# Loading the weights on ScalarE's DMA queue instead of SyncE's, beside the first load of x

## The chip, the cores and the metric

The kernel runs on one core of one Trainium2 chip. The metric is the device time of one execution in microseconds (us). Before the change three runs took 107.74, 108.19 and 108.18 us, a median of 108.18 us.

## What is computed

A small autoencoder with tied weights, all in float32. `x` is 512 x 10202 (sparse values, held dense), `w` is 10202 x 32 and `b` has 32 elements:

```
h      = sigmoid(x @ w + b)      # 512 x 32
y_pred = sigmoid(h @ w.T)        # 512 x 10202
```

About 21 MB of x are read and about 21 MB of y are written, each once; w is 1.3 MB.

## The kernel before

The host lays the inputs out before the launch: the vocabulary is padded to 10240 and cut into 80 tiles of 128 entries (`TILES`), and `x[half, partition, ...]` holds, for each of the two halves of the batch (`HALVES`, 256 rows each), those tiles with the vocabulary on the partitions. A half of x fills `x_sb`; it comes in two chunks of 40 tiles (`CUTS = [0, 40, 80]`), 5120 KB each, 40,960 contiguous bytes for each partition. `wb` holds w in the same tiles with the bias as one more column: 1280.5 KB, 10,244 bytes for each partition, loaded by one DMA into `wb_sb`.

There are five instruction streams that run side by side and wait for each other's semaphores.

- SyncE (`block.sync`, L81 to L101) issues every DMA of the kernel before. First `wb` (L83, semaphore `w_loaded`), then x of half 0 in two chunks (L89, semaphores `x_loaded[0]` and `x_loaded[1]`). Before it issues a chunk of half 1 into the same buffer, it waits for `x_used` (L87): chunk 0 of half 1 waits until TensorE has used chunk 0 of half 0, chunk 1 until it has used chunk 1. Then it waits for the output rows and issues five stores of y (L96 and L98): two of half 0 (5101 KB each), and of half 1 one of 2048 KB, one of 3053 KB and one of 5101 KB.
- GpSimd (L103 to L115) builds an identity matrix `ident` and a summing matrix `join`, and counts `masks_step` up.
- TensorE (L117 to L157) waits for the masks and for `w_loaded` (L119, L120), turns w by 20 transposes in three groups (L124), and waits until VectorE has copied them to `wT_sb` (L127). Then, for each half: for each of the two chunks it waits for `x_loaded[c]` (L133) and runs 40 tile matmuls (L136, 80 records in the trace, since each is recorded twice); one matmul with `join` adds up the four row groups (L143); after the sigmoid of h, 40 matmuls and as many again for the second 128 rows make the logits (L153).
- VectorE copies the turned w (L163) and the partial sums (L168).
- ScalarE (L170 to L186) counts `logits_free` up by four, waits for the masks, runs one tiny sigmoid into `warm` (L174) which brings its table load, waits for `w_loaded` (L175), and then computes h (L178) and all sigmoids of y (L183). y of half 0 is written to `y_sb`, y of half 1 over the space of x in `x_sb`.

The order of work around the change is the order in which SyncE's DMAs are issued, and the semaphores `w_loaded`, `x_loaded[c]` and `x_used`.

Of the kernel before, what the change touches and what calls it, by code (L numbers as in the profile page):

```python
# [32 lines left out]
def autoencoder(nc, x, wb, y):  # L33
    with ExitStack() as ctx:  # L34
        def sb(name, shape, dt=F32):
            return ctx.enter_context(nc.sbuf_tensor(name, shape, dt))
# [4 lines left out]
        def sem(name):  # L41
            return ctx.enter_context(nc.semaphore(name))
# [5 lines left out]
        wb_sb = sb("wb_sb", [P, TILES * D + 1])  # L48
# [13 lines left out]
        w_loaded = sem("w_loaded")  # L62
# [17 lines left out]

        @block.sync  # L81
        def _(sp):
            sp.dma_start(wb_sb[:, :], wb[:, :]).then_inc(w_loaded, 16)  # L83
            for half in range(HALVES):
                for c in range(CHUNKS):
                    if half > 0:
                        sp.wait_ge(x_used, (half - 1) * CHUNKS + c + 1)  # L87
                    begin, end = CUTS[c] * HB, CUTS[c + 1] * HB
                    sp.dma_start(x_sb[:, begin:end], x[half, :, begin:end]).then_inc(x_loaded[c], 16)  # L89
            stores = 0  # L90
            for half in range(HALVES):
                for b in range(BTILES):
                    for first, last in PIECES[half][b]:
                        begin, end = first * STRIP, min(last * STRIP, VOCAB)

                        sp.wait_ge(logits_free, PAIR_BUFFERS + half * HALF_PAIRS  # L96
                                   + (b * STRIPS + last) * PAIRS)
                        sp.dma_start(y[half, b, :, begin:end],  # L98
                                     y_home[half][:, b, begin:end]).then_inc(y_stored, 16)
                        stores += 1  # L100
            sp.wait_ge(y_stored, 16 * stores)  # L101
# [67 lines left out]

        @block.scalar  # L170
        def _(act):
            act.sem_inc(logits_free, PAIR_BUFFERS)
            act.wait_ge(masks_step, MASK_STEPS)
            nc.scalar.activation(warm[:, :], join[:, 0:1], ACT.Sigmoid)  # L174
            act.wait_ge(w_loaded, 16)  # L175
            for half in range(HALVES):
                act.wait_ge(total_ready, half + 1)  # L177
                nc.scalar.activation(h_sb[:, :], total_ps, ACT.Sigmoid,  # L178
                                     bias=wb_sb[:, TILES * D:TILES * D + 1]).then_inc(h_ready, 1)
                for n in range(HALF_PAIRS):  # L180
                    b, m = n // (STRIPS * PAIRS), n % (STRIPS * PAIRS)
                    act.wait_ge(logits_ready, half * HALF_PAIRS + n + 1)
                    nc.scalar.activation(  # L183
                        y_home[half][:, b, m * PAIR * BANK:(m + 1) * PAIR * BANK],
                        logits_ps[:, n % PAIR_BUFFERS, :, :],
                        ACT.Sigmoid).then_inc(logits_free, 1)  # L186
# [31 lines left out]
```

## Time and profile before

| | us |
|---|---|
| median of three runs | 108.18 (107.74 to 108.19) |
| the profiled execution, its own time | 108.54 |
| its span, from the first to the last instruction | 106.8 |
| TensorE matmul busy | 60.6 (57% of the span) |
| ScalarE busy | 39.3 (37%) |
| DMA: share of the 16 engines' span, queue q1 | 95.3% |
| DMA: mean rate | 405 GB/s |

Busy times of the compute engines overlap each other and the DMA. The 1.74 us between the span and the profiled execution's own time lie around the instructions. The span is divided among the engines by the profile, and the "chain that ended last" goes back from the last instruction to what released it. SPq is SyncE's instruction queue, q1 the hardware DMA queue that SyncE's instructions fill, q8 the queue by which engines fetch their instructions. In a table of windows, the DMA share and GB/s of a window are those of the packets that start in it, each counted with its whole length, so that in a short window a share can be far above 1.

### The profile page before, as it was taken

What the parts mean: (1) busy time and instruction counts of PE and PEld (TensorE: products, weight loads), DVE (VectorE), ACT (ScalarE), POOL (GpSimd) and SP (SyncE); (2) the same over time, 40 slices, a digit from 0 to 9 for tenths busy, and PEclk for the clock granted to TensorE, in tenths of its full rate; (3) what the DMA queues carried; (4) which work ended last, traced back from release to release, by engine and by line L of the source; (5) the groups of instructions that cost most, each with busy time, mean ns of one, the idle gap of its engine ahead of it and who ended that gap; (6) DMA issues with size and microseconds to landing.
All of it is one profiled execution on the core that took longest, in us unless ns stands there. A gap on an engine that the chain in (4) does not pass through costs nothing.

```text
span 106.8 us, 1163 instructions
## 1 busy us (share of the span) xinstructions
PE 60.6 (57%) x504; PEld 27.1 (25%) x504; DVE 3.9 (4%) x5; ACT 39.3 (37%) x44; POOL 2.1 (2%) x11
## 2 busy tenths in 40 slices
PE   0069001991009959999999997799999700000000
PEld 0069000450004524333334654333333100000000
DVE  0007400000000010000000001000000000000000
ACT  4000000000000016999999200499999960000000
POOL 5200000000000000000000000000000000000000
PEclk9999975599755999999999999999999965555555
DMA  3999979997999699988978999899979999999940
GB/s 69 391 522 491 430 307 491 491 491 298 430 491 491 292 445 491 491 368 368 482 321 367 459 428 474 367 459 443 443 334 427 486 427 445 419 443 459 459 183 15
DMA packets 1442, 43.21 MB, mean 405 GB/s; under 512 B 160, under 2 KB 160, under 8 KB 160
## 3 DMA queue, kind: packets, MB, share of 16 engines
q1 hardware_dynamic: 1440, 43.18, 95.3%
q8 instruction: 2, 0.03, 0.1%
HBM read 22.28 MB, written 20.89 MB: 404 GB/s over the span
## 4 chain that ended last, share of the span: by engine, by line
PE 31%; DMA 28%; ACT 18%; ACTq 1%; DVE 1%; SPq 1%; issue 1%
DMA x_sb<-x 28%; ACT x_sb L183 16%; PE logits_ps L153 16%; PE logits_ps L136 14%; PE logits_ps L143 1%; ACT y_sb L183 1%; ACT h_sb L178 1%; ACTq L34 1%; DVE partial_sb L168 1%; SPq L89 0%; SPq L83 0%; ACTq L177 0%
## 5 line engine op out<-in xcount | busy, mean ns | idle before, releaser
L153 PE MATMUL logits_ps<-wT_sb,h_sb 32*128 32x512 f32 x160 | 33.9, 634 | 1.5 <-ACT h_sb L178 1.2
L136 PE MATMUL logits_ps<-x_sb,wb_sb 128*32 128x256 f32 x320 | 20.9, 425 | 15.2 <-DMA x_sb<-x 15.2
L183 ACT ACTIVATE y_sb<-logits_ps 128x1024 f32<-128x1024 f32 x20 | 18.4, 1124 | 1.2 <-PE logits_ps L153 1.2
L183 ACT ACTIVATE x_sb<-logits_ps 128x1024 f32<-128x1024 f32 x20 | 18.4, 1124 | 1.2 <-PE logits_ps L153 1.2
L153 PEld LDWEIGHTS logits_ps<-wT_sb,h_sb 32*128 32x128 f32 x160 | 11.5, 183 | 23.1 <-ACT x_sb L183 10.3
L136 PEld LDWEIGHTS logits_ps<-x_sb,wb_sb 128*32 128x32 f32 x320 | 10.8, 122 | 25.4 <-DMA x_sb<-x 16.1
L178 ACT ACTIVATE h_sb<-logits_ps,wb_sb 128x256 f32<-128x256 f32 x2 | 0.9, 474 | 43.3 <-PE logits_ps L143 43.3
L124 PE MATMUL logits_ps<-ident,wb_sb 128*128 128x128 f32 x20 | 4.5, 422 | 6.3 <-DMA wb_sb<-wb 6.3
L124 PEld LDWEIGHTS logits_ps<-ident,wb_sb 128*128 128x128 f32 x20 | 4.1, 227 | 6.3 <-issue 6.3
L163 DVE COPY wT_sb<-logits_ps 128x1024 f32<-128x1024 f32 (+1 forms) x3 | 3.0, 1043 | 8.8 <-PE logits_ps L124 8.8
L168 DVE COPY partial_sb<-logits_ps 128x256 f32<-128x256 f32 x2 | 0.9, 426 | 53.6 <-PE logits_ps L136 53.6
L143 PE MATMUL logits_ps<-partial_sb,join 128*128 128x256 f32 x4 | 1.4, 431 | 1.1 <-DVE partial_sb L168 1.1
L174 ACT ACT_TABLE_LOAD x1 | 1.3, 1283 | 0.8 <-PEq L212 0.8
L113 POOL TENSOR_SCALAR_AFFINE_SELECT join<-join 128x128 f32<-128x128 f32 x4 | 1.2, 310 | 0.6
L143 PEld LDWEIGHTS logits_ps<-partial_sb,join 128*128 128x128 f32 x4 | 0.6, 188 | 2.1 <-DVE partial_sb L168 2.1
L174 ACT ACTIVATE warm<-join 128x1 f32<-128x1 f32 x1 | 0.2, 203 | 1.4 <-POOL join L113 1.4
L108 POOL TENSOR_SCALAR_AFFINE_SELECT ident<-ident 128x128 f32<-128x128 f32 x1 | 0.3, 294 | 0.2 <-POOL join L106 0.2
L105 POOL MEMSET ident<- 128x128 f32 x1 | 0.2, 206 | 0.3 <-POOLq L212 0.3
L106 POOL MEMSET join<- 128x128 f32 x1 | 0.2, 205 | 0.0
L212 POOL MEMSET const-float32-0.0<- 128x1 f32 x1 | 0.1, 99 | 0.2 <-issue 0.2
L212 POOL MEMSET const-bfloat16-1.0<- 128x1 bf16 x1 | 0.1, 102 | 0.0
L212 POOL MEMSET const-uint8-127<- 128x1 uint8 x1 | 0.1, 102 | 0.0
(1 smaller groups left out, 0.1 us busy)
## 6 DMA issues: line engine op xcount, KB each, us to landing
x_sb<-x SPq DMA_DIRECT2D x4, 5120.0 KB, 19.7
y<-y_sb SPq DMA_DIRECT2D x2, 5101.0 KB, 21.1
y<-x_sb SPq DMA_DIRECT2D x1, 5101.0 KB, 19.2
y<-x_sb SPq DMA_DIRECT2D x1, 3053.0 KB, 16.2
y<-x_sb SPq DMA_DIRECT2D x1, 2048.0 KB, 14.4
wb_sb<-wb SPq DMA_DIRECT2D x1, 1280.5 KB, 5.4
```

Source lines behind the costliest of these rows:

```text
L34: with ExitStack() as ctx:
L113: pool.affine_select(out=join_v, in_=join_v, compare_op=ALU.not_equal, fill=1.0, base=-g * D, pattern=[[0, GROUPS], [-1, D]], channel_mult ...
L124: turn = nc.tensor.transpose(logits_ps[:, bank // PAIR, bank % PAIR, at:at + P], wb_sb[:, k * P:(k + 1) * P], ident[:, :])
L136: step = nc.tensor.matmul(partial_ps[g * D:(g + 1) * D, :], wb_sb[:, t * D:(t + 1) * D], x_sb[:, t * HB:(t + 1) * HB], start=t < GROUPS, s ...
L143: nc.tensor.matmul(total_ps, join[:, :], partial_sb[:, :], start=True, stop=True).then_inc(total_ready, 1)
L153: step = nc.tensor.matmul(logits_ps[:, n % PAIR_BUFFERS, i, :], h_sb[rows, b * P:(b + 1) * P], wT_sb[rows, j * BANK:(j + 1) * BANK], start ...
L163: nc.vector.tensor_copy(wT_sb[:, first * BANK:last * BANK].rearrange("p (i f) -> p i f", f=BANK), logits_ps[:, first // PAIR, 0:last - fir ...
L168: nc.vector.tensor_copy(partial_sb[:, :], partial_ps).then_inc(partial_copied, 1)
L174: nc.scalar.activation(warm[:, :], join[:, 0:1], ACT.Sigmoid)
L178: nc.scalar.activation(h_sb[:, :], total_ps, ACT.Sigmoid, bias=wb_sb[:, TILES * D:TILES * D + 1]).then_inc(h_ready, 1)
L183: nc.scalar.activation(y_home[half][:, b, m * PAIR * BANK:(m + 1) * PAIR * BANK], logits_ps[:, n % PAIR_BUFFERS, :, :], ACT.Sigmoid).then_ ...
L212: nc = bacc.Bacc("TRN2", target_bir_lowering=False, num_devices=1)
```

## The change

The one DMA that loads w and the bias leaves SyncE's stream, where it was the first, and becomes the first instruction of ScalarE's stream. It has the same source, destination and semaphore. SyncE's first DMA is now chunk 0 of x.

```diff
         @block.sync
         def _(sp):
-            sp.dma_start(wb_sb[:, :], wb[:, :]).then_inc(w_loaded, 16)
             for half in range(HALVES):
                 for c in range(CHUNKS):
                     if half > 0:
@@
         @block.scalar
         def _(act):
+            act.dma_start(wb_sb[:, :], wb[:, :]).then_inc(w_loaded, 16)
             act.sem_inc(logits_free, PAIR_BUFFERS)
             act.wait_ge(masks_step, MASK_STEPS)
             nc.scalar.activation(warm[:, :], join[:, 0:1], ACT.Sigmoid)
```

## Rows read from the trace of the kernel before

**Rows 1.** The page, part 3: DMA packets, and the queues with their share of 16 engines

```profile
DMA packets 1442, 43.21 MB, mean 405 GB/s; under 512 B 160, under 2 KB 160, under 8 KB 160
q1 hardware_dynamic: 1440, 43.18, 95.3%
q8 instruction: 2, 0.03, 0.1%
```

**Rows 2.** The chain that ended last, in order of time: start us, us, what

```profile
1.65 30.30 DMA x_sb<-x
...
57.01 8.82 PE logits_ps L136 x160
```

**Rows 3.** The timeline, 0 to 30 us: start us, us, engine, line, operation [idle before <-releaser]

```profile
0.74 0.38 SPq L83 DMA_DIRECT2D wb_sb<-wb  x1
0.80 1.28 ACT L174 ACT_TABLE_LOAD   x1 [0.80 <-PEq L212]
...
1.17 23.56 SPq L89 DMA_DIRECT2D x_sb<-x  x3
...
3.45 0.20 ACT L174 ACTIVATE warm<-join 128x1 f32<-128x1 f32 x1 [1.37 <-POOL join L113]
...
6.31 4.50 PE L124 MATMUL logits_ps<-ident,wb_sb 128*128 128x128 f32 x20 [6.31 <-DMA wb_sb<-wb]
...
10.00 1.82 DVE L163 COPY wT_sb<-logits_ps 128x1024 f32<-128x1024 f32 x2 [0.48 <-PE logits_ps L124]
...
18.32 6.01 PE L136 MATMUL logits_ps<-x_sb,wb_sb 128*32 128x256 f32 x80 [7.51 <-DMA x_sb<-x]
```

**Rows 4.** The page, part 6: DMA issues, KB each, us to landing

```profile
x_sb<-x SPq DMA_DIRECT2D x4, 5120.0 KB, 19.7
...
wb_sb<-wb SPq DMA_DIRECT2D x1, 1280.5 KB, 5.4
```

**Rows 5.** Table of windows, by the DMA packets that start in them: GB/s is last

```profile
core 0: us, PE busy (x) PEld busy (x) DVE busy (x) ACT busy (x) POOL busy (x), PEclk, DMA share, GB/s
...
3.00:3.50 0.50, 0.00 (x0) 0.00 (x0) 0.00 (x0) 0.05 (x1) 0.31 (x1) 1.00 1.16 492
17.50:18.00 0.50, 0.00 (x0) 0.00 (x0) 0.00 (x0) 0.00 (x0) 0.00 (x0) 0.50 3.05 1311
29.60:30.10 0.50, 0.00 (x0) 0.00 (x0) 0.00 (x0) 0.00 (x0) 0.00 (x0) 0.50 3.05 1311
...
103.25:103.50 0.25, 0.00 (x0) 0.00 (x0) 0.00 (x0) 0.00 (x0) 0.00 (x0) 0.50 0.38 163
103.50:104.30 0.80, 0.00 (x0) 0.00 (x0) 0.00 (x0) 0.00 (x0) 0.00 (x0) 0.50 0.00 0
104.30:104.40 0.10, 0.00 (x0) 0.00 (x0) 0.00 (x0) 0.00 (x0) 0.00 (x0) 0.50 0.95 408
```

**Rows 6.** SyncE's timeline: its DMA issues, chunks of half 1, stores of half 1

```profile
24.41 13.99 SPq L89 DMA_DIRECT2D x_sb<-x  x2
...
72.56 15.00 SPq L98 DMA_DIRECT2D y<-x_sb  x3
```

**Rows 7.** Table of windows, by TensorE's granted clock (PEclk); columns as in rows 5

```profile
6.00:10.80 4.80, 4.49 (x20) 4.13 (x20) 2.03 (x2) 0.00 (x0) 0.00 (x0) 1.00 0.95 410
10.80:14.50 3.70, 0.01 (x1) 0.00 (x0) 1.02 (x2) 0.00 (x0) 0.00 (x0) 1.00 0.82 354
14.70:18.30 3.60, 0.00 (x0) 0.00 (x0) 0.00 (x0) 0.00 (x0) 0.00 (x0) 0.50 1.16 501
18.30:21.30 3.00, 2.98 (x28) 1.38 (x32) 0.00 (x0) 0.00 (x0) 0.00 (x0) 0.50 1.01 437
21.50:24.30 2.80, 2.80 (x56) 1.32 (x44) 0.00 (x0) 0.00 (x0) 0.00 (x0) 1.00 1.08 468
```

**Rows 8.** DMA queues in the window 25 to 27 us: packets, MB, share of 16 engines

```profile
q8 instruction: 1, 0.02, 3.0%
```

## Prediction

> **What bounds the kernel now.** I read the DMA queues first. Their packets fill 95.3% of the time of all 16 engines [rows 1], so apart from the first two and the last few microseconds the engines are never out of work. 43.2 MB have to move whatever the order, and the end of the kernel is set by those bytes, as long as no engine runs dry on the way. The chain that ended last says the same of the first stretch: from 1.65 to 31.95 us it is only x's load [rows 2].
>
> Then I read the timeline of the first 30 us for what the moved load decides [rows 3]. w is issued at 0.74 us, and TensorE's transposes start at 6.31, when it has landed. They take 4.50 us, and VectorE's last copy ends at 10.00 + 1.82 = 11.82: from w's landing to a turned w is 5.5 us. TensorE then waits, since chunk 0 of x lands at 18.3. Its 40 tile matmuls take 6.01 us, and at 24.4 SyncE may issue chunk 0 of half 1 [rows 6]. So w has 18.3 - 11.8 = 6.5 us of slack ahead of chunk 0, and behind it lies a second one, which the DMA decides. Chunk 1 keeps the engines busy until about 30.0, and the next load must be in the queue before that.
>
> **How fast the queue works.** In the window from 17.5 to 18.0 us, 1311 GB/s x 0.5 us = 655 KB start, which is 16 packets of 40,960 bytes, one for each engine; 3.05 x 16 x 0.5 us / 16 = 1.5 us each [rows 5]. That is where chunk 1 begins. From 29.6 to 30.1 there are 16 again: 12.1 us for a chunk, eight packets on each engine. In the window at 3.0, 246 KB are 24 packets of w (10,244 bytes), and 1.16 x 16 x 0.5 / 24 = 0.39 us each. Eight of them are 3.1 us. w landed 5.4 us after its issue [rows 4], so 2.3 us are latency. Chunk 0's data ended by 18.0 and its first matmul began at 18.32, so 0.4 us of these are completion, and 1.9 us lie between an issue and an engine at work.
>
> **The change part by part.** (a) SyncE no longer issues w: 0.38 us, and x's first load is issued at 0.74 instead of 1.17. This gains nothing in the sum: the engines begin at the first issue, which stays at 0.74, and w's packets are still owed. If the engines had really waited for x's issue, it would be up to 0.43 us; they had not, as w's packets bridge it.
>
> (b) ScalarE issues w. The row nearest to its cost is SyncE's 0.38 us. Its first instruction begins at 0.80, a table load of 1.28 us; behind it the warm-up waits for the masks until 3.45 [rows 3]. Moved back by 0.38, the table load ends at 2.46, so 0.99 us of cover is left. Without that cover it would still cost nothing, as ScalarE's next work is h, near 39 us. Its wait for `w_loaded` (L175) has nothing behind it until then. If the table load is put ahead of the DMA, w is issued at 2.08, not 0.80, which counts in (c). ScalarE's count of `logits_free` moves by 0.38 us, and TensorE asks for it only after the transposes.
>
> (c) w's landing. Both transfers now wait at each engine, eight packets of 1.5 us and eight of 0.39. No row shows two queues at once, so I bound it. Lower end: w keeps its place in front, 6.3. In between, equal bytes for both: 3.1 us become 6.2, so 9.4. Packets taken in turn, one of each: eight rounds of 1.9 are 15.2 us, just the time that both took before, so w's last packet is either right before or right behind chunk 0's last one; landing 16.8 or 18.3. If x is one packet ahead because ScalarE issues late, 19.8 (18.3 + 1.5). I take 18.3: turns by packets, and SyncE's 0.74 comes ahead of ScalarE's 0.80. Chunk 0 lands at 18.3 at the latest in all of these, as the bytes ahead of it are w's at most.
>
> (d) TensorE. From w's landing L, turned w is at L + 5.5, and the 40 tile matmuls follow. At the high clock they take 8.82 / 2 = 4.4 us (the 160 records of half 1 [rows 2]); the 6.01 us of before had their first 3.0 us at granted clock 0.50 after an idle stretch [rows 7]. Now the transposes run directly ahead of them, longer than those 3.0 us, so I take 4.4; the other bound is 6.0. With L = 18.3, chunk 0 of half 1 is issued at 18.3 + 5.5 + 4.4 = 28.2. It was 24.4: 3.8 us later.
>
> (e) Who feels it. SyncE issues nothing else in that time. The load has to be issued by 30.0 - 1.9 = 28.1, so the engines run dry for 0.1 us. And not every engine sets the end: the last packet of all starts at 104.3 to 104.4, the one before it at 103.25 to 103.5 and none between [rows 5], so one engine is about 1.0 us behind the others. It is already behind at 31.5: the chain's load lands at 31.95, 1.5 us after the 30.4 that 30.0 + 0.4 would give. An instruction fetch of 16 KB, 3.0% x 16 x 2 us = 0.96 us long, ran among its packets [rows 8]. That engine isn't dry until an issue after 29.6, and the others have 1.0 us to give. Cost 0. The later issues have more room: half 1's chunk 1 is issued at 24.41 + 13.99 - 0.33, about 38.1, and its turn comes 12.1 us after 29.6, at 41.7; the last store goes out at 87.2 with 19.2 us left, of which 12.1 + 1.9 + 0.4 are its own. TensorE starts chunk 1 at 31.99 as before, since 28.2 is earlier.
>
> **Sum.** 106.8 + 0 - 0 = 106.8 us of span, 108.54 with what lies around it, against that execution's own 108.54; it lay 0.36 above the median. On the median: 108.2 us.
>
> **A rule weighed.** The DMA share shows the engines at 95.3% [rows 1]. The Trainium skill, "DMA: Bandwidth & Descriptors", section "Rules for kernel authors", says that spreading DMAs over several issuing engines does not help bandwidth, as they run on the same 16 engines; it only saves issue time. By it the most to be gained is the 0.38 us of issue, and by the row nothing. The same page, "Queues, rings and completion order", says that an engine takes turns between queues only at the end of a packet of about 9 to 17 descriptors. By that w's eight pieces go as one block, in front of chunk 0's or behind it.
>
> **Rivals.**
> Late feed (slower): no row shows TensorE's clock after 17 idle us; after 3.8 idle us it was 0.50 [rows 7]. If transposes and copies run 3.1 us at half rate, 1.55 us are lost, and the issue goes out at 29.8. The other engines are dry for 1.7 us, of which 1.0 is slack: +0.7 to 0.8, 109.0 us. w landing at 19.8 gives nearly the same at the high clock, and both together an issue at 31.3, +2.3, 110.4. This decides from an issue later than 29.1. For it: w's 6.5 us of slack are used up. Against: before, the transposes ran at once after 6.3 idle us with granted 1.00.
>
> Early w (no change): equal bytes or w in front gives a landing at 6.3 to 9.4, transposes over by 15 and everything from 18.3 on as before. Cost 0, 108.2 us. For it: nothing here shows that an engine must finish 40 KB of x before it looks at w. w as one block behind chunk 0's, on each engine, is a landing at 18.3 too, with chunk 0 earlier, at 15.2: also 108.2; 0.10 of the 0.40 below is this one.
>
> Gain: the instruction fetch lies in the window that opens 0.6 us after the end of chunk 0's matmuls [rows 8] and, if it is TensorE's, moves with it. Where the issue comes near 29, it falls into the short dry stretch and delays no packet. The slowest engine can gain until the next one sets the end, 1.0 us at most; I put 0.5, and (a)'s 0.4 beside it: 107.6 us.
>
> Not as said: if the two DMAs were serialized with w first, 108.2 us.
>
> **How the numbers follow.** Likeliest outcome, engines fed or dry within the slack: w late with the high clock 0.40, w early 0.23, serialized 0.03: 0.66 in all. Late feed 0.19, gain 0.15. A measurement of this kernel tells about 0.5%, 0.54 us, from no change: faster 0.15, same 0.66, slower 0.19. The range goes down to 107.5, the gain case, and up to 109.4, which holds the late feed of 109.0 and leaves out its worst combination.
>
> **What would show it.** The transposes' start gives L (right if near 18.3; early w if under 10). The issue of half 1's chunk 0 should be at 28.2; a window near 30 to 31 us with no packets in flight, for longer than 1 us, is the late feed. The DMA share should stay near 95%, and the last load's turn near 41.7. I am wrong if the issue comes after 29.1, if packets of the two queues slow each other (over 1.5 and 0.39 us each), or if the slowest engine is another one.

## The result, and the profile after

The changed kernel takes 109.86 us (median of six runs, 109.36 to 110.86) against 108.19 us for the kernel before (six runs, 107.74 to 108.39): ratio 1.0176, 95% interval 1.0143 to 1.0209. It is slower by 1.7 us, where no change was forecast. The profiled execution took 109.88 us with a span of 108.1. Executions more than 1.5% above the fastest one of their kernel count as slow, and the medians and ratios below leave them out.

Part 3 of the page, the DMA queues:

```profile
DMA packets 1442, 43.21 MB, mean 400 GB/s; under 512 B 160, under 2 KB 160, under 8 KB 160
## 3 DMA queue, kind: packets, MB, share of 16 engines
q1 hardware_dynamic: 1296, 41.87, 92.5%
q10 hardware_dynamic: 144, 1.31, 2.9%
q8 instruction: 2, 0.03, 0.1%
```

w now has a queue of its own, q10. The same 43.21 MB move at 400 instead of 405 GB/s; 92.5 + 2.9 is 95.4%, as in [rows 1]. But of a longer span: 0.954 x 108.1 - 0.953 x 106.8 = 1.4 us more with a packet in flight on each engine. So a part of the loss is packets that took longer, not engines without one. Now the timeline of the first 36 us, beside [rows 3]:

```profile
0.73 0.39 ACTq L171 DMA_DIRECT2D wb_sb<-wb  x1
...
1.23 1.28 ACT L174 ACT_TABLE_LOAD   x1 [1.23 <-PEq L212]
...
3.44 0.20 ACT L174 ACTIVATE warm<-join 128x1 f32<-128x1 f32 x1 [0.93 <-POOL join L112]
...
19.07 3.95 PE L123 MATMUL logits_ps<-ident,wb_sb 128*128 128x128 f32 x20 [19.07 <-DMA wb_sb<-wb]
...
22.62 1.82 DVE L162 COPY wT_sb<-logits_ps 128x1024 f32<-128x1024 f32 x2 [0.35 <-PE logits_ps L123]
...
24.79 4.52 PE L135 MATMUL logits_ps<-x_sb,wb_sb 128*32 128x256 f32 x80 [1.77 <-DVE wT_sb L162]
...
30.90 4.52 PE L135 MATMUL logits_ps<-x_sb,wb_sb 128*32 128x256 f32 x80 [1.58 <-DMA x_sb<-x]
```

SyncE's queue, the same DMA that [rows 6] show at 24.41:

```profile
29.37 0.33 SPq L88 DMA_DIRECT2D x_sb<-x  x1
```

w lands 13 us later than before, and everything up to the reload of x's space is pushed back by it: transposes at 19.07, tile matmuls at 24.79, the next load at 29.37. What the engines then did is in the table of windows, columns as in [rows 5]:

```profile
29.00:29.50 0.50, 0.31 (x8) 0.00 (x0) 0.00 (x0) 0.00 (x0) 0.00 (x0) 1.00 0.00 0
29.50:30.00 0.50, 0.00 (x0) 0.00 (x0) 0.00 (x0) 0.00 (x0) 0.00 (x0) 1.00 0.14 33
30.00:31.00 1.00, 0.10 (x4) 0.10 (x8) 0.00 (x0) 0.00 (x0) 0.00 (x0) 1.00 1.99 573
...
31.40:31.50 0.10, 0.10 (x8) 0.09 (x4) 0.00 (x0) 0.00 (x0) 0.00 (x0) 1.00 1.29 410
31.50:31.80 0.30, 0.30 (x15) 0.14 (x7) 0.00 (x0) 0.00 (x0) 0.00 (x0) 1.00 0.00 0
31.80:31.90 0.10, 0.10 (x8) 0.10 (x4) 0.00 (x0) 0.00 (x0) 0.00 (x0) 1.00 1.54 410
...
42.50:43.00 0.50, 0.50 (x5) 0.09 (x2) 0.00 (x0) 0.50 (x1) 0.00 (x0) 1.00 0.19 82
43.00:43.50 0.50, 0.50 (x4) 0.29 (x4) 0.00 (x0) 0.50 (x2) 0.00 (x0) 1.00 2.50 1065
...
105.50:105.65 0.15, 0.00 (x0) 0.00 (x0) 0.00 (x0) 0.00 (x0) 0.00 (x0) 0.50 0.00 0
105.65:105.75 0.10, 0.00 (x0) 0.00 (x0) 0.00 (x0) 0.00 (x0) 0.00 (x0) 0.50 0.95 408
105.75:108.10 2.35, 0.00 (x0) 0.00 (x0) 0.00 (x0) 0.00 (x0) 0.00 (x0) 0.50 0.00 0
```

In the kernel before 16 packets start from 29.6 to 30.1 [rows 5], the next chunk's first on all engines but one. Here nothing of x starts from 29.0 to 30.0 (the 33 GB/s are 16 KB, an instruction fetch). From 30 to 31 us 573 KB start, 14 packets, and 1.99 x 16 / 14 = 2.3 us each instead of 1.5. The last two engines get their first packet only in the windows at 31.4 and 31.8, and that of 31.8 takes 1.54 x 16 x 0.1 = 2.5 us. The next change of chunk, at 41.7 to 42.1 on most engines before, comes at 43.0 to 43.5. That is the dry stretch which the prediction held for a rival: 1.3 us. The last packet of the kernel starts at 105.65 to 105.75, also 1.3 us later than in [rows 5].

### The profile page after: what moved, and what is told of

It is laid out like the page before. It is cut to its first block, busy times and chain, and to the rows that moved or that the text cites. A ratio compares the mean times of both kernels' runs of the same rounds, so it can differ in the third digit from the quotient of the medians.

```text
span 108.1 us, 1163 instructions
## 1 busy us (share of the span) xinstructions
PE 57.3 (53%) x504; PEld 25.9 (24%) x504; DVE 3.9 (4%) x5; ACT 39.3 (36%) x44; POOL 2.1 (2%) x11
## 2 busy tenths in 40 slices
DMA packets 1442, 43.21 MB, mean 400 GB/s; under 512 B 160, under 2 KB 160, under 8 KB 160
## 3 DMA queue, kind: packets, MB, share of 16 engines
q1 hardware_dynamic: 1296, 41.87, 92.5%
## 4 chain that ended last, share of the span: by engine, by line
DMA 49%; ACT 17%; PE 10%; ACTq 1%; DVE 0%; SPq 0%; issue 0%
DMA x_sb<-x 49%; ACT x_sb L183 16%; PE logits_ps L135 8%; PE logits_ps L152 1%; ACTq L34 1%; PE logits_ps L142 1%; ACT h_sb L178 0%; DVE partial_sb L167 0%; SPq L88 0%
## 5 line engine op out<-in xcount | busy, mean ns | idle before, releaser
L135 PE MATMUL logits_ps<-x_sb,wb_sb 128*32 128x256 f32 x320 | 18.1, 380 | 3.7 <-DMA x_sb<-x 1.9
L123 PE MATMUL logits_ps<-ident,wb_sb 128*128 128x128 f32 x20 | 4.0, 385 | 19.1 <-DMA wb_sb<-wb 19.1
L135 PEld LDWEIGHTS logits_ps<-x_sb,wb_sb 128*32 128x32 f32 x320 | 10.1, 110 | 11.7 <-DMA x_sb<-x 2.9
```

Source lines behind the costliest of these rows:

```text
L123: turn = nc.tensor.transpose(logits_ps[:, bank // PAIR, bank % PAIR, at:at + P], wb_sb[:, k * P:(k + 1) * P], ident[:, :])
L135: step = nc.tensor.matmul(partial_ps[g * D:(g + 1) * D, :], wb_sb[:, t * D:(t + 1) * D], x_sb[:, t * HB:(t + 1) * HB], start=t < GROUPS, s ...
```

## The experiments

Theory: an issue of half 1's chunk 0 after 28.1 us leaves the engines dry, and each microsecond of lateness costs one. (28.1 is the prediction's figure for the last moment at which the load may be issued.) w is late since each engine takes whole packets of the two queues in turn. Rivals: the two queues cost something themselves; the earlier stores of y do (they go out at 47.8 instead of 50.4, since the later stages of half 0 run earlier); the slack of 1.0 us is real.

**Refill in two.** Edit to the changed kernel (with the counts of `x_loaded` and of VectorE's wait to match):

```diff
+        LOADS = [[(0, 0, 40), (1, 40, 80)], [(0, 0, 20), (0, 20, 40), (1, 40, 80)]]
...
-                    step.then_inc(x_used, 1)
+                        if t in (19, 39, 79):
+                            step.then_inc(x_used, 1)
```

> The changed kernel, with half 1's chunk 0 loaded by two DMAs: the first 20 tiles as soon as TensorE has used those, the other 20 after its 40. Nothing else moves; w still lands near 18.7 us. Dry-queue theory: the first of them is issued near 24.8 + 2.3 = 27.1 instead of 29.4 us, before the engines have finished chunk 1 (29.5 to 30.2), so there is no stretch without packets and no restart with slow packets near 30 us; the chunk's data end at 41.7 to 42.2 on most engines instead of 42.8 to 44.7, and the median is 108.2 us (ratio to before 1.000, against 1.018 of the changed kernel). Rival, the two queues themselves: if sharing the engines between two DMA queues costs the time, or stores of y that start earlier do, nothing is mended and it stays at 109.5 to 110.

Measured: 108.05 us (ten runs, 107.61 to 109.06), ratio 1.0012 (0.9975 to 1.0049). Two DMA queues, w as late as ever and the earlier stores, and the loss is gone: the issue of the next load is what matters. The profiled execution was the longest, 109.06. Its tile matmuls ran slowly at first, so the first refill was issued at 29.05 instead of 27.1, still too late; that can be why the spread is wide, but no execution with an early refill was profiled. Three runs lay at 108.9 to 109.1, the other seven at 107.6 to 108.3.

**Late turns.** Edit to the kernel before, one line in TensorE's stream:

```diff
+            pe.wait_ge(x_loaded[0], 16)
             for first, last in TURNS:
```

> The kernel before, w first on SyncE's queue, with one wait more: TensorE waits for chunk 0 of x before the transposes, so that they run at 18.3 instead of 6.3 us, as in the changed kernel, with a single DMA queue. Dry-queue theory: transposes, copies and 40 tile matmuls end near 18.3 + 5.7 + 4.5 = 28.5, the next load is issued at 28.6 against the 28.1 that my prediction took as the last moment, and the engines are dry for some tenths of a microsecond; 108.6 to 109.2 us, most of what the change cost. Rival, the two queues themselves: there is only one queue here, so 108.2.

Measured: 109.82 us (109.05 and 110.59; the two others took 110.85 and 111.67), against 108.12. With a single queue and w early this costs about as much as the change, and all four lie above the highest of the kernel before, 108.93: the second queue is not needed for the loss. The next load went out at 30.51, not at 28.6. Two stretches of TensorE and one of the DMA, from tables of windows of this kernel:

```profile
24.30:27.60 3.30, 3.27 (x32) 1.59 (x36) 0.00 (x0) 0.00 (x0) 0.00 (x0) 1.00 0.92 397
27.60:30.50 2.90, 2.84 (x52) 1.34 (x44) 0.00 (x0) 0.00 (x0) 0.00 (x0) 1.00 0.55 232
...
30.00:30.50 0.50, 0.44 (x11) 0.00 (x0) 0.00 (x0) 0.00 (x0) 0.00 (x0) 1.00 0.00 0
30.50:31.00 0.50, 0.48 (x12) 0.32 (x16) 0.00 (x0) 0.00 (x0) 0.00 (x0) 1.00 0.00 0
31.00:31.50 0.50, 0.50 (x16) 0.33 (x12) 0.00 (x0) 0.00 (x0) 0.00 (x0) 1.00 1.14 328
31.50:32.00 0.50, 0.50 (x16) 0.29 (x12) 0.00 (x0) 0.00 (x0) 0.00 (x0) 1.00 3.04 901
```

32 matmul records in 3.3 us are 0.103 us each, 52 in 2.9 are 0.056: the first stretch ran at half rate, though the table prints a clock of 1.00 for it. The trace's first clock record stands at 27.6 us; what the column prints ahead of it isn't measured. So TensorE was still at 1.2 GHz nine microseconds after it had begun at 18.48.

**First load in four.** Edit to the changed kernel, in SyncE's loop for half 0, chunk 0 only (the wait for it then counts 64):

```diff
-                    sp.dma_start(x_sb[:, begin:end], x[half, :, begin:end]).then_inc(x_loaded[c], 16)
+                    for at in range(begin, end, size):      # size: ten tiles, 10,240 bytes
+                        sp.dma_start(x_sb[:, at:at + size],
+                                     x[half, :, at:at + size]).then_inc(x_loaded[c], 16)
```

> The changed kernel, with half 0's chunk 0 loaded by four DMAs of ten tiles each, so that its packets are 10,240 bytes long, like those of w. If the engines take whole packets of the two queues in turn, eight packets of w now wait for eight short ones of x: w lands near 1.9 + 8 x 0.77 + 0.4 = 8.5 us instead of 18.7, transposes are done by 15, chunk 0 is used at 24.4 as before and the median is 108.2. If they take turns by something else (bytes, or w's whole block behind the first DMA of x), w lands at 8 as well only for the block, and for a rule by queue priority it stays at 18; then it stays at 109.5 to 110. Rival, the two queues themselves: w early, but still 109.5 or more.

Measured: 107.88 us (ten runs), ratio 0.9993 (0.9957 to 1.0028). The timeline:

```profile
9.72 3.85 PE L127 MATMUL logits_ps<-ident,wb_sb 128*128 128x128 f32 x20 [9.72 <-DMA wb_sb<-wb]
...
18.70 6.62 PE L139 MATMUL logits_ps<-x_sb,wb_sb 128*32 128x256 f32 x80 [5.13 <-DMA x_sb<-x]
```

w is there at 9.7 instead of 19.1 us (8.5 was expected; the last engine's eighth packet of w ends at 9.1). Chunk 0 still lands at 18.7. Nothing but the length of x's packets changed.

**w in two.** Edit to the changed kernel, in ScalarE's stream (waits for `w_loaded` then ask for 32):

```diff
-            act.dma_start(wb_sb[:, :], wb[:, :]).then_inc(w_loaded, 16)
+            for lo, hi in ((0, 1280), (1280, 2561)):
+                act.dma_start(wb_sb[:, lo:hi], wb[:, lo:hi]).then_inc(w_loaded, 16)
```

> The changed kernel, with w loaded by two DMAs of half the columns each, on ScalarE's queue: 16 packets of 5,124 bytes on each engine instead of eight of 10,244, same bytes. If whole packets are taken in turn, the sixteenth of them comes behind the sixteenth packet of x: w lands near 1.9 + 16 x 1.71 + 0.4 = 29.6 us, chunk 1 of x by 30.4 as ever, chunk 0 is used near 29.6 + 5.7 + 4.5 = 39.8, the engines are dry from 30 to about 41.5, and the kernel takes about 119 to 120 us. If turns are by bytes or by time, w lands no later than 18.7 and it is 110.

Measured: 122.27 us (121.44 and 123.10), ratio 1.133 (1.123 to 1.143). The timeline, and a table of windows:

```profile
30.97 4.50 PE L123 MATMUL logits_ps<-ident,wb_sb 128*128 128x128 f32 x20 [30.97 <-DMA wb_sb<-wb]
...
31.00:40.00 9.00, 7.65 (x80) 6.12 (x84) 3.05 (x3) 0.00 (x0) 0.00 (x0) 1.00 0.01 2
```

Same bytes of w, twice as many packets, and w lands behind the sixteenth packet of x, which is the end of chunk 1. Nine microseconds pass with no packet of x or w. The next load is issued at 41.40, and 41.4 - 28.1 = 13.3 against 14.2 measured. Turns by bytes or by time are out.

**Refill late, with two, four, six and eight sigmoids.** Edit to the kernel before, in ScalarE's stream, with SyncE's wait for `refill` ahead of half 1's chunk 0 (N = 4, 6, 8, and then 2):

```diff
             act.wait_ge(w_loaded, 16)
+            act.wait_ge(x_used, 1)
+            for i in range(N):
+                nc.scalar.activation(y_sb[:, 0, i * 1024:(i + 1) * 1024], wT_sb[:, 0:1024],
+                                     ACT.Sigmoid).then_inc(refill, 1)
+            act.wait_ge(refill, N)
```

> The kernel before, one DMA queue, w early and TensorE untouched: only the issue of half 1's chunk 0 is held back, by four sigmoids of 128 x 1024 on the idle ScalarE after TensorE has used chunk 0 (about 0.95 us each, into space that is written again later). Issue near 24.4 + 3.9 = 28.3 instead of 24.4 us. The prediction's model (last moment 28.1, then 1.0 us of slack of all engines but the slowest): dry for 0.2 us, cost 0, 108.2. Model without slack, in which a dry queue is paid in full and each engine's first packet after it takes 0.7 us more, as in the changed kernel: about 0.2, plus up to 0.7 where the engine ran dry at all: 108.4 to 109.0.

> The same with six sigmoids: issue near 30.2 us. The prediction's model: dry for 2.1 us, of which 1.0 is slack: +1.1, 109.3. Without slack and with the slow first packets: +2.1 to +2.8, 110.2 to 110.9.

> The same with eight sigmoids: issue near 32.1 us. The prediction's model: 4.0 - 1.0 = +3.0, 111.2. Without slack and with the slow first packets: +4.0 to +4.7, 112.2 to 112.9. Between six and eight both say a slope of one: each microsecond of later issue costs one.

> The kernel before with the issue of half 1's chunk 0 held back by two sigmoids only: near 27.1 us, read from the earlier ones, which took 1.0 us each from 25.1. In the changed kernel, with late turns, and with four, six and eight sigmoids, the chunk's data ended on the middle engine 13.8 to 14.0 us after the issue, 12.1 of it the transfer; so the last moment is 29.9 - 1.8 = 28.1 and here no engine runs dry: its data end at 42.0 as before and the median is 108.2. If a load issued shortly before the queue is empty costs as well, or the sigmoids cost something themselves, it is 108.7 or more.

Measured, in order of the issue; "chunk ends" is the time at which the middle one of the engines has moved half 1's chunk 0, read from the trace's single packets. Issue, chunk end and span are those of the one profiled execution:

| kernel | issue | chunk ends | after issue | median (runs) | over before | span |
|---|---|---|---|---|---|---|
| before | 24.41 | 42.00 | in the queue | 108.19 | | 106.8 |
| two sigmoids | 27.77 | 42.05 | in the queue | 107.91 (10) | -0.3 | 105.8 |
| four | 29.16 | 43.12 | 13.96 | 109.70 (2) | 1.5 | 108.4 |
| changed kernel | 29.37 | 43.31 | 13.94 | 109.86 (6) | 1.7 | 108.1 |
| late turns | 30.51 | 44.39 | 13.88 | 109.82 (2) | 1.7 | 108.8 |
| six | 31.23 | 45.05 | 13.82 | 111.42 (4) | 3.3 | 109.4 |
| eight | 33.00 | 46.90 | 13.90 | 112.93 (4) | 4.8 | 111.6 |

The sigmoids took 1.0 us each and were issued later than I had counted, but the table goes by the issue. With two, ratio 0.9989 (0.9970 to 1.0008): held back by 3.4 us and nothing lost. With six 1.0312 (1.0231 to 1.0393), with eight 1.0413 (1.0316 to 1.0511). A refill into empty queues takes 13.9 us, 12.1 of them the transfer, so an issue costs what it comes behind 29.9 - 1.8 = 28.1: with eight 33.00 - 28.1 = 4.9 against 4.8, with six 3.1 against 3.3. With four (108.88 and 110.51; two others took 110.94 and 110.98) and with late turns it agrees only within 0.7 us: 1.1 against 1.5 and 2.4 against 1.7. The 1.8 us have two parts: the first packet starts 0.9 to 1.0 us after the issue in all five, and the rest is that it takes about 2.3 us instead of 1.5. So a load issued between 28.1 and 28.9 would still find its queue filled; no run lies between 27.77 and 29.16, and what such an issue costs is not shown.

**First store later.** Edit to the kernel before:

```diff
                         sp.wait_ge(logits_free, PAIR_BUFFERS + half * HALF_PAIRS
-                                   + (b * STRIPS + last) * PAIRS)
+                                   + (b * STRIPS + last) * PAIRS
+                                   + (2 if half == 0 and b == 0 else 0))
```

> The kernel before, with the first store of y issued two pairs of logits later, near 52.2 instead of 50.4 us, still before the last load has left the engines (54.4). In the traces so far the last packets of x ahead of the first stores take 2.2 us instead of 1.5, and there were more of them where the store was issued earlier (32 in the changed kernel, issued at 47.8; 20 in the kernel before, at 50.4; 2 in the kernel with the first load in four, at 51.3). If the early issue of the store is what slows them, the change has a second cost by its earlier stores, and here the slow packets vanish and the time is 0.5 to 0.9 us under the kernel before: 107.4. If they are slow for another reason, 108.1 as before, and the changed kernel's cost is that of the dry stretch alone.

Measured: 107.15 us (four runs, 106.65 to 107.77), ratio 0.9878 (0.9802 to 0.9954), faster than both kernels. One window, of the changed kernel, the kernel before and this one, in three fences:

```profile
51.00:54.00 3.00, 3.00 (x16) 0.90 (x12) 0.00 (x0) 3.00 (x5) 0.00 (x0) 1.00 1.00 328
```

```profile
51.00:54.00 3.00, 3.00 (x16) 0.90 (x12) 0.00 (x0) 3.00 (x5) 0.00 (x0) 1.00 1.19 374
```

```profile
51.00:54.00 3.00, 3.00 (x16) 0.90 (x12) 0.00 (x0) 3.00 (x5) 0.00 (x0) 1.00 1.03 429
```

A share of 1.00 carries 328 GB/s in the changed kernel, 1.19 carries 374 before and 1.03 carries 429 here: 328, 314 and 417 GB/s for a share of one. The DMA engines are as busy in all three, and move less where the store already stands in their queue behind the last packets of x. Added up over the trace's single packets from 47 to 62 us this is 1.02 us for each engine before, 1.39 in the changed kernel and 0.13 here. By this, 0.4 us of the change's cost could be its earlier stores.

**The changed kernel, its store later.** The same edit to the changed kernel, with 6 instead of 2.

> The changed kernel with the first store of y issued six pairs of logits later, near 53.3 instead of 47.8 us (x's last load leaves the engines at 56.4 to 58.8 there, and would leave them 1.1 to 1.4 us earlier without the slow packets). Two costs theory: the slow packets near 52 to 56 us vanish (1.39 us for each engine in the changed kernel, 1.02 in the kernel before), the dry stretch at 30 us and its slow packets stay; 109.9 - 1.3 = 108.6 us, between the kernel before and the changed one, and 1.4 above the kernel before with its store later (107.15), which is the dry stretch alone. One cost theory, in which only the dry stretch counts: the same 109.9.

Measured: 109.21 us (six runs at 108.94 to 109.53; two others took 111.08 and 111.62), ratio 1.0094 (1.0061 to 1.0128) against 1.0176 of the changed kernel. The window again:

```profile
51.00:54.00 3.00, 3.00 (x16) 0.90 (x12) 0.00 (x0) 3.00 (x5) 0.00 (x0) 1.00 1.03 437
```

The slow packets are gone and the time falls, which the theory with only one cost denies. But by 0.65 us, not the 1.3 expected; it stays 2.1 us above its counterpart (107.15), where the changed kernel lay 1.7 above. So these runs don't show that the earlier stores are a part of the change's cost: the kernel before gained more from a later store than the changed one. The two intervals together leave about 1.4 to 3.2 us for the dry stretch, so a cost above the 1.3 us by which the middle engine is late isn't shown either.

**w beside short loads, store later.** First load in four, and the store one pair later.

> The changed kernel with half 0's chunk 0 loaded by four DMAs (w lands at 9.7 us instead of 19) and the first store of y one pair later, near 52.2 us: the two cures together. No dry stretch, no slow packets ahead of the store: 107.1 us like the kernel before with its store later (107.15), so w on the second queue then costs nothing and brings nothing. If the second queue had a gain of its own, under 106.8; if it had a cost of its own, over 107.6.

Measured: 107.35 us (seven runs, 107.09 to 107.64), ratio 0.9915 (0.9886 to 0.9944). Beside the 107.15 (0.9802 to 0.9954) of the kernel before with its store later, no gain and no cost of w on ScalarE's queue can be told from noise once x's packets are as short as its own.

**Changed kernel with a warm clock.** Edit, ahead of TensorE's wait for w (105 transposes in a row, then in a second kernel 128 in a loop of eight times sixteen):

```diff
             pe.wait_ge(masks_step, MASK_STEPS)
+            for i in range(105):
+                nc.tensor.transpose(logits_ps[:, 3, 1, 0:P], ident[:, :], ident[:, :])
```

> The changed kernel with 105 transposes of the identity matrix (results never read) ahead of TensorE's wait for w, from 3.4 to some 16 or 17 us, so that TensorE comes warm to w at 19.0. In the changed kernel the 20 transposes of w took 3.95 us, 0.225 us apart until the granted clock's first record at 22.3; in others 4.50, and in the kernel with late turns the tile matmuls began slowly too. Clock theory: now they are 0.11 us apart and take 2.3 us, the 40 tile matmuls 4.5, and the next load is issued near 19.0 + 2.3 + 1.2 + 4.5 = 27.0 instead of 29.4, before 28.1: no dry stretch and no slow packets at 30 us. What is left of the change's cost is its earlier store (near 47.8 us, 1.4 us of slow packets for each engine instead of 1.0): 108.4 to 108.8, and the runs lie closer together than the 109.4 to 110.9 of the changed kernel. If the clock was not low, the transposes take 4 us as before and it stays at 109.9.

Measured: 110.14 us (four runs, 109.64 to 111.21), ratio 1.0196 (1.0116 to 1.0276): no gain. The spare work ended at 16.6, and w came at 19.7, after 3.1 idle us. The clock fell again at 20.1.

> The run before missed its aim: the spare transposes ended at 16.6, w landed at 19.7 (an instruction fetch of the longer program at 17.2 lay among its packets), and after 3.1 idle us the granted clock was 0.50 from 20.1 to 23.5. Here they are 128 in a loop of eight times sixteen, 0.11 us each once the clock is high: over near 19.3, right when w lands. Clock theory: transposes of w in 2.3 us, tile matmuls in 4.5, next load issued near 27.4, before 28.1; no dry stretch, no slow packets near 30 us, 108.4 to 108.8 us. If it is still issued after 28.1, it costs 1 us for each us after that, as in the runs with sigmoids.

Measured: 110.60 us (four runs, 110.24 to 110.97), ratio 1.0246 (1.0202 to 1.0290). The timeline:

```profile
19.36 2.35 PE L126 MATMUL logits_ps<-ident,wb_sb 128*128 128x128 f32 x20
20.44 2.95 DVE L165 COPY wT_sb<-logits_ps 128x1024 f32<-128x1024 f32 x3 [20.44 <-PE logits_ps L126]
23.73 6.21 PE L138 MATMUL logits_ps<-x_sb,wb_sb 128*32 128x256 f32 x80 [2.02 <-DVE wT_sb L165]
```

The transposes now take 2.35 us, as forecast, against 3.95 in the changed kernel and 4.50 before: those had run at 1.2 GHz wholly or in part. But TensorE then waited 2.0 us for the copies, the granted clock was 0.50 from 24.4 to 27.8, and the tile matmuls took 6.21 us instead of 4.52. The next load went out at 30.00, later than without the spare work, and 30.0 - 28.1 = 1.9 of the 2.7 us are the dry stretch. That a kept-up clock would bring the issue ahead of 28.1 is therefore not shown.

## Why the prediction was wrong

(a) and (b) were right: the first issue stays at 0.73, ScalarE's instruction takes 0.39 us, its table load ends at 2.51, and nothing waited for it.

(c) was right in its mechanism. w's transposes began at 19.07, against a landing forecast at 18.3; packets are taken in turn, as the two kernels with other packet lengths show. It was off by 0.8 us: 0.4 is w's last packet, which ended at 18.3 where chunk 0's ended at 17.9 before, since the engines lay further apart, and the rest is what followed until TensorE began, 0.75 instead of 0.4 us. The Trainium skill, "DMA: Bandwidth & Descriptors", section "Queues, rings and completion order", has the engine switch between queues only after a packet of several descriptors. Here it switched after every single 40,960-byte piece: w in eight pieces lands with the eighth piece of x, and in sixteen with the sixteenth.

(d) was 1.2 us short in the sum: an issue at 28.2 forecast and 29.37 measured. 0.8 is the landing, 0.2 the way from w to turned matrix and into the first matmul (24.79 - 19.07 = 5.7 instead of 5.5), 0.1 the matmuls, 0.1 the wait and the queue. My low rival for the clock missed too: the 1.00 in [rows 7] ahead of 10.8 us, on which I let the transposes count as fast, precedes the trace's first clock record. They took 0.225 us each, and 0.11 with the clock high, so the 5.5 us already held the low clock. What it can still cost is on the tile matmuls: 6.2 us in the runs in which the clock rises late. That alone moves the issue by 1.7 us, and could be the wide spread of the changed kernel; only one of its executions was profiled.

(e) is the step that failed: the 1.0 us of slack that set the cost to 0. By the prediction's own sum the issue at 29.37 makes 1.3 us dry less 1.0, a cost of 0.3; 1.7 were measured. The point from which lateness counts, 28.1, came out of the runs too, though not for the reason given: an engine has its first packet 1.0 us after the issue, not 1.9, and the rest is that this packet is slow.

The others did have a lead over the slowest engine at 30 us. In the kernel before, 15 engines finish chunk 1 by 30.04 and the sixteenth, held up by the first fetch, at 31.49; it finishes half 1's chunk 0 at 43.61, 1.6 us behind the middle one, and it is the last to pass into the stores, at 57.52. The next, at 56.55, is the one held up by a second fetch at 52.63. What the prediction missed is that the slowest engine doesn't stand still. The first fetch moved with chunk 0's matmuls and ran at 29.89, so in the changed kernel no engine was behind at 30.4, and all sixteen waited for the refill. The last of them got its first packet at 31.84, and that took 2.47 us; in the kernel before the slowest engine went on at 31.49 with packets of 1.51. That is 0.35 + 0.96 = 1.3 us, and it is found again at every later point: the last engine finishes half 1's chunk 0 at 44.89, passes into the stores at 58.85, and the spans are 108.1 and 106.8. Why two engines got their first packet a microsecond after the others isn't known; the trace doesn't say which of them had the fetch.

Nor did the lead save time where the fetch kept its place. With four, six and eight sigmoids it ran at 27.0, and the last engine finished half 1's chunk 0 only 0.3, 1.9 and 3.8 us later than before, while the middle one was 1.1, 3.0 and 4.9 later: there the slack was paid out. But it passed into the stores 1.6, 2.2 and 4.9 us later, and with six, where another fetch ran at 58.53, the span grew by 2.6. The times fit a later fetch that makes another engine the last. That the fetches make the stragglers is argued from these times; no run took a fetch away.

The gain rival put the first fetch into the dry stretch, and it ran there; the gain it expected from that wasn't there, since all 16 engines were late by then. One thing did come earlier: chunk 1 lands without its straggler, TensorE begins it at 30.90 instead of 31.99, and the first store goes out at 47.77 instead of 50.35. The rival "late feed" had the place, the point of decision within 1 us and a price of 0.7 to 0.8; the price by the runs is issue minus 28.1, with no deduction.

The rule of the Trainium skill, "DMA: Bandwidth & Descriptors", section "Rules for kernel authors", that more issuing engines do not help bandwidth, held: 107.35 and 107.15 us for the two kernels without either loss.

## What to carry to other kernels

Two DMA queues share an engine by whole packets, one of each in turn, so a small transfer with short rows beside one with long rows finishes with it, not ahead of it: put what is needed first into a queue first, or cut the big rows to the small one's length. In a kernel bound by its bytes ask for every load not when it lands but when its last user releases the buffer for the next issue, and hold that against the end of the queue minus the latency of an issue; past that point each microsecond costs about one. One engine that ends behind the others is slack for them only if what holds it up stays where it is: here an instruction fetch moved with the code that the change delayed.

## What was new of the hardware

A store that already stands in the queue slows the last loads ahead of it: 17 packets of x took over 1.9 us, 2.4 on average instead of 1.5 in the kernel before, 2 in the kernel with the store later, and issuing that store 1.9 us later (at 52.3 instead of 50.4, 1.8 us ahead of the load's end on the middle engine) made the whole kernel 1.2% faster. The cause inside the DMA engine is not known from these runs.

After a dry stretch the first packet takes 2.0 to 2.8 us instead of 1.5 on nearly every engine, as at the very start. And how long TensorE keeps to 1.2 GHz after it starts differs between executions of the same instructions: from 19 us on the first rise came at 22.3 us in the changed kernel, at 28.5 in the one with the refill in two.
